# The sum of a rotary embedding, moved from a pool-engine instruction to an adding DMA

### What is the reference?

```python
def rotary_xpos(q, k):
    ...
    q = q * cos * scale + rotate_half(q) * sin * scale
    k = k * cos / scale + rotate_half(k) * sin / scale
    return (q, k)
...
q = l2norm(q) * qs
k = l2norm(k) * ksc
q, k = rotary_xpos(q, k)
o = local_attention(q, k, v)
...
x = x + _L0_attn_ref(xn, ...) + _L0_ffn_ref(xn, ...)      # layer 0
xn = _layernorm(x, axis=-1)
x = x + _L1_attn_ref(xn, ...) + _L1_ffn_ref(xn, ...)      # layer 1
```

### Which lines change?

The pool engine no longer adds with an instruction; it issues a DMA that reads `rot_b[:, i % 2]` and adds it onto `rot[:, i]` in SBUF (256 KB, 128 partitions of 2 KB). The semaphore of the sum becomes two, one for each buffer, each raised by 16 when a DMA has landed; the multiplication by the norms and VectorE's next write of the buffer wait on them.

```diff
-    n_rot = plan.count("POOL", {"wQK"})
...
-        rot_added = sem("rot_added")
+        rot_added = [sem(f"rot_added{k}") for k in range(2)]
...
                     elif kind == "wQK":
                         _, u, i = item
                         pool.wait_ge(dve_used, ring.dve[item])
-                        nc.gpsimd.tensor_tensor(rot[:, i, :], rot[:, i, :], rot_b[:, i % 2, :], ALU.add)\
-                            .then_inc(rot_added, 1)
+                        nc.gpsimd.dma_start(rot[:, i, :], rot_b[:, i % 2, :], accum_op=ALU.add).then_inc(rot_added[i % 2], 16)
...
                         pool.wait_ge(norm_step, n_norm[("wNORM", u)])
-                        pool.wait_ge(rot_added, n_rot[("wQK", u, i)])
+                        pool.wait_ge(rot_added[i % 2], 16 * ((NI * u + i) // 2 + 1))
...
-                        n = n_rot[item]
-                        if n > 2:
-                            dve.wait_ge(rot_added, n - 2)
+                        n = NI * u + i
+                        if n >= 2:
+                            dve.wait_ge(rot_added[i % 2], 16 * (n // 2))
```

### Where does the old version spend its time?

How to read it: one execution, slowest core, us unless ns; L and a number is a source line. 1 busy time by engine, 2 the same in 40 slices (tenths; PEclk the granted TensorE clock), 3 DMA queues, 4 the chain that set the end, 5 groups by cost and what they waited for, 6 DMA issues and landing times.

```text
span 730.4 us, 16442 instructions
## 1 busy us (share of the span) xinstructions
PE 680.6 (93%) x5848; PEld 569.7 (78%) x5848; DVE 592.1 (81%) x1323; ACT 541.2 (74%) x1508; POOL 500.3 (69%) x618
## 2 busy tenths in 40 slices
PE   5677999999899999989899999999999999999996
PEld 3456877767676777767688888898888998898995
DVE  5987878878787888879987797998788887887774
ACT  5557879888878898787778785676776667666663
POOL 5897978999889999999876464365354544544342
PEclk9688999999999999999999999999999999999999
DMA  6300000001110000210000000000000000000000
GB/s 213 109 23 1 3 23 23 24 1 45 27 29 2 24 22 24 70 40 24 23 1 2 23 1 1 2 1 15 1 1 2 15 1 1 1 1 16 1 1 15
DMA packets 14992, 15.65 MB, mean 21 GB/s; under 512 B 1728, under 2 KB 12736, under 8 KB 14912
## 3 DMA queue, kind: packets, MB, share of 16 engines
q1 hardware_dynamic: 14912, 14.61, 7.2%
HBM read 7.26 MB, written 1.05 MB: 11 GB/s over the span
## 4 chain that ended last, share of the span: by engine, by line
PE 70%; DVE 12%; POOL 8%; ACT 6%; issue 4%; DMA 0%; DVEq 0%; POOLq 0%; ACTq 0%
PE bank L221 15%; PE bank L223 14%; PE bank L222 14%; PE bank L1129 8%; PE bank L1268 3%; PE bank L1242 3%; PE bank L1251 2%; PE bank L1220 2%; ACT weights L705 2%; POOL rot L557 2%; DVE rot_b L987 2%; PE y_ps L221 2%; DVE sumsq L969 1%; PE y_ps L223 1%; PE y_ps L222 1%
## 5 line engine op out<-in xcount | busy, mean ns | idle before, releaser
L595 POOL TENSOR_TENSOR weights<-weights,inv 128x512 f32<-128x512 f32 (+3 forms) x144 | 143.4, 1006 | 124.2 <-DVE inv L916 124.0
L698 ACT ACTIVATE weights<-bank,negmax 128x512 f32<-128x512 f32 (+3 forms) x144 | 98.1, 682 | 38.8 <-issue 13.3
L721 ACT CAST WH<-bank 128x512 fp32r<-128x512 f32 (+3 forms) x144 | 82.1, 574 | 40.6 <-PE bank L1129 40.1
L923 DVE TENSOR_TENSOR WL<-bank,WH 128x512 fp32r<-128x512 f32 (+3 forms) x144 | 94.7, 660 | 17.8 <-PE bank L223 9.4
L909 DVE TENSOR_REDUCE negmax<-bank 128x1 f32<-128x512 f32 (+3 forms) x144 | 95.1, 660 | 6.5 <-PE bank L223 3.5
L705 ACT ACTIVATE weights<-bank,wnegmax 128x128 f32<-128x128 f32 x256 | 91.9, 389 | 6.2 <-DVE wnegmax L994 2.9
L557 POOL TENSOR_TENSOR rot<-rot,rot_b 128x512 f32<-128x512 f32 x64 | 82.1, 1282 | 14.8 <-DVE rot_b L987 14.5
L1129 PE MATMUL bank<-ident,weights 128*128 128x128 f32 x552 | 84.6, 274 | 1.9 <-ACT weights L698 1.3
L221 PE MATMUL bank<-WH,VH 128*128 128x256 f32 x280 | 81.8, 292 | 0.7 <-DVE WL L923 0.7
L222 PE MATMUL bank<-WL,VH 128*128 128x256 f32 x280 | 79.6, 284 | 0.0
L223 PE MATMUL bank<-WH,VL 128*128 128x256 f32 x280 | 79.5, 284 | 0.0
(11 more groups left out here) (185 smaller groups left out, 2031.8 us busy)
## 6 DMA issues: line engine op xcount, KB each, us to landing
V<-V SPq DMA_DIRECT2D x32, 192.0 KB, 2.9
V<-l_w_all_in SPq DMA_DIRECT2D x6, 259.5 KB, 2.9
gl<-l_w_all_in SPq DMA_DIRECT2D x6, 259.5 KB, 3.2
x_tok<-l_x_in SPq DMA_DIRECT2D x4, 256.0 KB, 5.4
out_dram<-x_tok SPq DMA_DIRECT2D x4, 256.0 KB, 2.3
KT<-l_rotary_in SPq DMA_DIRECT2D x1, 512.0 KB, 4.2
tables<-l_w_all_in SPq DMA_DIRECT2D x1, 512.0 KB, 3.6
tables<-l_w_all_in SPq DMA_DIRECT2D x1, 448.0 KB, 3.3
```

What stands on the lines that cost most here:

```text
L595: nc.gpsimd.tensor_tensor(w, w, inv[:, T % 8:T % 8 + 1].to_broadcast([P, n]), ALU.mult)\
L698: nc.scalar.activation(weights[:, k, 0:n], ps[:, 0:n], ACT.Exp, bias=negmax[:, T % 8:T % 8 + 1], accum_out=rowsum[:, T % 8:T % 8 + 1]).the ...
L721: nc.scalar.copy(WH[:, half % 2, 0:n, q:q + P], ps[:, 0:n * P].rearrange("p (k q) -> p k q", q=P))\
L923: nc.vector.tensor_tensor(WL[:, half % 2, 0:n, q:q + P], ps[:, 0:n * P].rearrange("p (k q) -> p k q", q=P), f32(WH[:, half % 2, 0:n, q:q + ...
```

### What were the times without the change?

| | |
|---|---|
| median of 3 runs | 731.69 us (731.2 to 732.35) |
| the profiled execution | 732.45 us, its span 730.4 us |
| PE busy | 680.6 us, 93% |
| DVE busy | 592.1 us, 81% |
| ACT busy | 541.2 us, 74% |
| POOL busy | 500.3 us, 69% |
| additions (L557, POOL) | 64, 82.1 us, 1282 ns each |
| DMA packets | 14992, 15.65 MB |

### What did the forecast say?

It took PE and the pool engine as nearly full from 100 to 350 us. A chain gain of 3.4 us less 1 us of VectorE waits gave about 2.5 us net: 729 us, range 718 to 743.

### Faster or slower?

Slower: a run takes 2.6% more time than it did.

The changed kernel took 752.47 us (median of 4 runs, 750.26 to 753.43), against 732.02 us for the kernel before in the runs taken with it: a ratio of 1.0264, 95% interval 1.0246 to 1.0281. It is 20 us slower. The profiled execution took 750.26 us, its span 748.2 us, 17.8 us more than before.

A forecast was written before the change was run, and what follows sets the result against it.

The forecast's parts named there:

- The pool engine is nearly full, but relieving it can give little: From 100 to 350 us POOL is busy 229.19 of 250 us; it can hand PE at most 14.4 us.
- An issue costs the pool engine about 1.0 us, against 1.28 us for the addition: At the 64 sums, about 1.0 us per issue gains the pool engine 18 us, the chain only 3.4 us.
- The sum lands 3.5 to 4 us after the issue, and the pool instructions in between hide it: Before the multiplication, at least five pool instructions of about 1 us hide the 3.5 to 4 us landing.
- VectorE loses about 1 us to waits for a sine buffer: VectorE may refill a sine buffer only when its addition has landed; 1 us taken off for such waits.
- The strongest way to a slower kernel is an issue that takes longer than the addition did: Issue holds the pool engine 1.6 us: it loses 20 us, half reaches the end, 742 us; slower overall 0.36.
- The net is a gain of 2.5 us: Whole kernel: 3.4 us gained on the chain, less 1 us of VectorE waits, about 2.5 us; faster 0.46.

### Why was the prediction wrong?

The prediction was 729 us, range 718 to 743, with a gain as the likeliest case. The kernel took 752.5 us, 20 us more than before.

- *The pool engine is nearly full, but relieving it can give little.* Right. With the addition left out altogether, neither instruction nor DMA, the kernel took 727.7 us, 5.9 us less than the kernel before in the runs taken with it.
- *An issue costs the pool engine about 1.0 us, against 1.28 us for the addition.* Close in length, 0.914 us, and the engine was freed of more than that: where work was waiting, its next instruction started 0.62 us after an issue, against 1.24 us after an addition (medians). Its busy time fell from 500.3 to 476.9 us.
- *The sum lands 3.5 to 4 us after the issue, and the pool instructions in between hide it.* Right: 3.3 us, and the pool engine's multiplications had no idle time ahead of them.
- *VectorE loses about 1 us to waits for a sine buffer.* Right in kind: it waited for a sum once, for 0.5 us.
- *The strongest way to a slower kernel is an issue that takes longer than the addition did.* Wrong. The issue was shorter, and the kernel slower all the same.
- *The net is a gain of 2.5 us.* This sum failed for a term that it left out: what the issue does to VectorE's other instructions. VectorE was counted as an engine with time to spare that could only be held up at the two sine buffers.

The main cause of the 20 us is that term. Behind a DMA issue the pool engine's instructions overlap by 0.3 us each, so that it has no gap for 4.0 to 9.6 us at the five places that matter, and a VectorE instruction on SBUF operands alone that comes then can stand until the stretch ends: one normalisation of 128x128 elements took 7.17 us where its median is 0.34. At the five places where this happened the work behind fell back by 17.0 of the 17.8 us by which the profiled execution grew; a part of that is the clock that TensorE lost after the longest wait. With all 64 DMAs kept and only a wait added behind the first instruction after each, so that the pool engine's instructions came apart again, the kernel took 737.7 us, 4.2 us over the kernel before. With five of the 64 additions put back, those ahead of the five stretches, it took 738.5 us. With the DMAs cut to 4 bytes per partition, so that the issue was left but hardly a transfer, it took 749.2 us; the kernel before took 733.6 us in the runs taken with these three.

Two views hid this. The chain of waits shows most of the 7.17 us as "issue", a piece of 4.69 us, because the profile shows no semaphore that ended it; and the median of the instruction is the same in both kernels, only the longest tells. The profile of before had the sign: these instructions had longest times of 1.0 to 1.5 us beside medians of 0.2 to 0.7, 0.8 to 1.0 us more, about the length of one pool instruction, and none of VectorE's instructions that touch PSUM lasted more than 0.02 us over its median.

The Trainium skill, page "SBUF — State Buffer", section "SBUF: two separate sides", says that VectorE and the pool engine share a pair of SBUF ports by an exclusive lock held for a whole instruction, and that VectorE needs it for operations with two SBUF inputs or in a two-port mode. The trace agrees in which instructions wait, and before the change in how long: `tokbuf` never lasted over 1.32 us, about one pool instruction more than its median. After it one lasted 7.17 us, across eight pool instructions, the issue among them, so there the end of one overlapped instruction did not let VectorE in.

Why the instructions overlap was not isolated. The Trainium skill, page "Perfetto Trace Analysis", section "Per-engine timelines", says that two of the pool engine's processors write the descriptors of such a DMA. That these two then trail the others through the following instructions, until a wait lets them catch up, would fit a lag that lasts until the engine runs empty; no run here shows the processors apart.

### What carries over to other kernels?

Before work is moved to a DMA that the pool engine issues, look at what VectorE does on SBUF operands alone in the microseconds behind each issue: not the issue's own 0.9 us but an unbroken run of pool instructions behind it may hold VectorE. Here a wait for the instruction behind each issue cut the loss from 20 to 4.2 us, and five additions left on the pool engine, ahead of the five worst stretches, cut it to 4.9 us; neither made the change a gain. And before relieving a busy engine, leave its work out once: 80 us off an engine that was 92% busy from 100 to 350 us were worth 5.9 us.

### What did the runs show of the hardware?

- A DMA issue changed the timing of later pool instructions that have nothing to do with it: multiplications of 128x512 went from 1.04 to 1.3 us from start to end while still starting every 1.00 us, and one wait for an instruction's end brought them back to 1.04.
- An adding DMA within SBUF of 256 KB landed 3.3 us after its issue, against 3.1 us for a plain one of 192 KB.
- A VectorE wait cost more than the time that it added. With the 7.17 us instruction the four `tokbuf` took 7.94 us instead of 4.31, 3.6 us more, and the products behind them fell back by 5.8 us. TensorE was busy for 2.01 of the 7 us from 360 us on, and its granted clock then was 0.50, the lower level of 1.2 GHz, from 367 to 372 us; in the same work of the kernel before it stayed at 1.00. The windows views of the kernel after and, last, of the kernel before, then the chain of waits of the kernel after:

```profile
360.00:367.00 7.00, 2.01 (x9) 1.30 (x7) 7.00 (x2) 3.44 (x5) 7.00 (x8) 0.92 0.41 94
367.00:372.00 5.00, 3.94 (x14) 3.24 (x15) 4.42 (x9) 1.72 (x4) 1.33 (x2) 0.50 0.00 0
...
351.00:356.00 5.00, 4.13 (x24) 3.14 (x25) 4.89 (x8) 1.82 (x5) 5.00 (x6) 1.00 0.00 0
```

```profile
362.38 4.69 issue
...
368.06 1.09 PE bank L1067 x4
369.15 0.43 PE bank L221
...
375.60 0.23 PE bank L221
```

A matmul of 512 columns adds 0.43 us to the chain at the lower clock and 0.23 us a few microseconds later; by the ratio of these rows the 4.5 us from 368.06 to 372.57 would have taken about 2.4 us at the higher clock, an estimate.
